# Loading an expert's down weights from ACT's queue and its gate and up weights from SyncE's, in an attention and mixture-of-experts layer

## The chip, the cores and the metric

One NeuronCore of one Trainium2 chip runs the whole program. The metric is the device time of one execution in microseconds (us). The kernel before has a median of 1457.14 us over three runs (1456.4 to 1460.1).

## What is computed

Two sequences of 1024 tokens with 512 features pass through a modulated attention layer (16 heads, causal), and then through a modulated feed-forward layer, all in fp32. The change touches only the feed-forward part:

```python
logits = x @ gate_w.T; scores = softmax(logits)
topk_w, topk_idx = top_k(scores, 6)            # 64 experts, 6 per token
buf = tokens sorted by expert, at most 128 per expert
g = silu(einsum('ech,ehf->ecf', buf, w_gate))  # h = 512, f = 352
u = einsum('ech,ehf->ecf', buf, w_up)
d = einsum('ecf,efh->ech', g * u, w_down)
y = for each token the sum of topk_w * its rows of d
y = y + silu(x @ sh_gate.T) * (x @ sh_up.T) @ sh_down.T   # shared expert, 704 wide
out = x1 + gb * y
```

## The kernel before

The program is written out by hand for each engine. SyncE (SP), GpSimd (POOL), TensorE (PE), ScalarE (ACT) and VectorE (DVE) each run their own list in order and meet at semaphores. The attention part takes the first half of the time; the gating and the first shared passes follow; the routed stage runs from about 843 to 1400 us of the span.

**Order of the work.** The feed-forward part is a list of items (`order`): 16 tiles of 128 tokens for the shared expert, in two passes (halves) each, and 64 routed experts in one pass each. Nine shared tiles come first, four more are spread between the routed experts (one after each 13 experts or so), and three come last. `passes` numbers the passes n, and item m of a routed expert has its number e.

**A routed pass on the engines.** PE does for pass n: the gate product `half(n, 0)` (L1061), the transposes of the hidden rows of the pass before (`turn_hidden`, L1080), the transposes of the next item's token rows (`turn_rows`, L1050), the up product `half(n, 1)` (L1061, which raises `u_mm`), and the down product of the pass before (`down`, L1101). ACT does silu (L1285), the upper part of the hidden rows (L1277), the copy of the next token rows (L1263) and the upper part of the down weights (`wd_hi`, L1294). DVE does the lower part of the hidden rows (L1662), the weighting of the result of pass n - 2 (L1684, L1689), gate times up (L1716) and the lower part of the down weights (`wd_lo`, L1720).

**Weights.** One buffer `wbuf` holds the weights of an expert: 1408 KB gate and up (`gu_of`) and 704 KB down (`wd_of`, in two DMAs of 512 and 192 KB). There are WB = 3 buffers. SP loads all three pieces (`load_weights`, L507 to L512), and they count on one semaphore `w_in`. For expert e of 3 and above SP first waits until expert e - 3 has done its up product (`u_mm`) and until DVE has read its down weights (`wd_lo`). PE waits for `w_in` ahead of the gate product, and ACT ahead of `wd_hi`.

**Token rows in and out.** POOL issues both. `gather` (L525) fetches the 128 token rows of an item from DRAM into one of XB = 6 buffers `xe` by an indirect DMA. An expert's result is added into `out` in DRAM by an indirect DMA with an add (L809), the scatter. Since two experts may add to the same token, POOL waits ahead of each scatter until the scatter before it has landed (`added`). Its list for item m is: gather of item m + 6, wait for the result `d_out` of m, wait for scatter m - 1, scatter m. So a late scatter makes the next gathers late as well.

Of the kernel before, what the change touches and what calls it, by code (L numbers as in the profile page):

```python
# [22 lines left out]
P = 128  # L23
# [10 lines left out]
KD = D // P  # L34
# [10 lines left out]
FC = -(-F // P)  # L45
# [37 lines left out]
def build(nc, x, wqkv, bqkv, wo, bo, gatew, wgu, wd, shgu, shd, c, wmod, out):  # L83
# [11 lines left out]
    with ExitStack() as ctx:  # L95
# [376 lines left out]
        xt_mm = sem("xt_mm")  # L472
        w_in = [sem(f"w_in{u}") for u in range(WB)]
        out_base = [sem(f"out_base{it}") for it in range(NGRP)]
# [31 lines left out]

        def load_weights(sp, buf, gu_rows, wd_rows, done):  # L507

            sp.dma_start(gu_of(buf), gu_rows.rearrange("p (k f) -> p k f", k=KD)).then_inc(done, 16)
            sp.dma_start(wd_of(buf)[:, 0:FC - 1, :],  # L510
                         wd_rows[0:(FC - 1) * P, :].rearrange("(k p) d -> p k d", p=P)).then_inc(done, 16)
            sp.dma_start(wd_of(buf)[0:FR, FC - 1, :], wd_rows[(FC - 1) * P:F, :]).then_inc(done, 16)  # L512

# [70 lines left out]
        with nc.Block() as block:  # L584
            @block.sync
            def _(sp):
# [116 lines left out]
                for q in range(HALVES):  # L703
                    load_weights(sp, sh_raw[q], shgu[q], shd[q], sh_in)
                    sp.wait_ge(sh_in, 48 * (q + 1))
                load_weights(sp, wbuf[0], wgu[0], wd[0], w_in[0])
                store_x1(2)
# [8 lines left out]
                for e in range(1, E):  # L716
                    if e == WB:
                        for u in range(2):
                            sp.wait_ge(placed[u], NGRP // 2 * GT * TOPK * 16)
                        sp.dma_start(slots[:, :, :], slot_dram.rearrange("(p e) w -> p e w", e=E))\  # L720
                            .then_inc(slots_in, 16)
                    if e >= WB:
                        sp.wait_ge(u_mm, last_unit[routed_item[e - WB]] + 1)
                        sp.wait_ge(wd_lo, e - WB + 1)
                    load_weights(sp, wbuf[e % WB], wgu[e], wd[e], w_in[e % WB])

# [90 lines left out]
            def _(pe):  # L817
# [291 lines left out]
                for n, (m, q) in enumerate(passes):  # L1109
                    kind, e = item(m)  # L1110
                    if kind == "routed":
                        pe.wait_ge(w_in[e % WB], (e // WB + 1) * 48)
                    else:
# [16 lines left out]
            def _(act):  # L1130
# [150 lines left out]
                for n, (m, q) in enumerate(passes):  # L1281
# [7 lines left out]
                    if kind == "routed":  # L1289
                        if e >= 2:  # L1290
                            act.wait_ge(d_mm, last_unit[routed_item[e - 2]] + 1)
                        act.wait_ge(w_in[e % WB], (e // WB + 1) * 48)
                        for rows, ks in FULL_AND_REST:
# [474 lines left out]
```

## Time and profile before

| what | value |
|---|---|
| median of 3 runs | 1457.14 us |
| profiled execution, its own time | 1456.2 us |
| span of that execution | 1454.4 us |
| PE busy | 1353.3 us (93%) |
| DVE / ACT / POOL busy | 838.9 / 593.2 / 399.0 us |
| granted TensorE clock, mean | 0.980 |
| longest share of the chain that ended last | the scatter's DMAs, 28% |

The page divides the span in 40 slices of some 36 us. The routed stage fills the slices from the 24th on. "Busy" is time in which an instruction was under way; what an engine waits for ahead of an instruction is in the waits. A landing time is from the issue of a DMA to its last byte.

### The profile page before, as it was taken

To read this page: it belongs to the slowest core of one execution; us is meant where nothing else is said; L and a number is where in the kernel's file an instruction comes from. 1 tells how busy PE (TensorE), PEld (TensorE's weight loads), DVE (VectorE), ACT (ScalarE), POOL (GpSimd) and SP (SyncE) were. 2 spreads that over 40 slices of the span, in tenths; PEclk is the share of its full clock that TensorE was granted. 3 is DMA by queue.
4 is the path that set the end of the run, shared out by engine and by line. 5 is a ranking of instruction groups with operands and counts; after the bars stand their busy time and mean duration, and the time that the engine had idled before them with its cause. 6 is when DMAs were issued, how large, how long until landed. Compare 5 with 4: busy or idle time off the path is not lost. (4 is left out here: it accounts for less than half of the span.)

```text
span 1454.4 us, 25335 instructions
## 1 busy us (share of the span) xinstructions
PE 1353.3 (93%) x8816; PEld 947.1 (65%) x8816; DVE 838.9 (58%) x1672; ACT 593.2 (41%) x1304; POOL 399.0 (27%) x364
## 2 busy tenths in 40 slices
PE   6999989998999998877789999999999899999997
PEld 3456555665666564553778877777677677777676
DVE  3556655665657565788475336656646545655562
ACT  2356656564656563532222123323323333323321
POOL 0120202011110270007826732332333223333331
PEclk9999999999999999998899999999999999999999
DMA  8672505150523296335212479989989989999952
GB/s 325 152 214 72 117 18 117 38 117 20 116 72 83 74 175 228 109 106 179 86 33 49 125 203 338 346 254 339 335 234 348 315 247 324 346 293 286 330 124 37
DMA packets 85928, 266.27 MB, mean 183 GB/s; under 512 B 14688, under 2 KB 15072, under 8 KB 76256
## 3 DMA queue, kind: packets, MB, share of 16 engines
q1 hardware_dynamic: 61776, 216.97, 45.2%
q0 software_dynamic: 24016, 47.55, 15.6%
q8 instruction: 78, 1.28, 0.4%
q14 instruction: 58, 0.48, 0.1%
HBM read 191.97 MB, written 41.58 MB: 161 GB/s over the span
## 5 line engine op out<-in xcount | busy, mean ns | idle before, releaser
L1061 PE MATMUL psum<-wbuf,arena 128*128 128x352 f32 x1024 | 324.1, 459 | 0.0
L1370 DVE TENSOR_REDUCE arena2b<-psum 128x1 f32<-128x128 f32 (+7 forms) x256 | 192.1, 753 | 145.5 <-PE psum L894 143.0
L1061 PEld LDWEIGHTS psum<-wbuf,arena 128*128 128x128 f32 x1024 | 189.0, 190 | 87.6 <-DMA wbuf<-wd 0.4
L1162 ACT ACTIVATE arena2b<-psum,arena2b 128x128 f32<-128x128 f32 (+7 forms) x256 | 190.0, 743 | 129.4 <-DVE arena2b L1370 124.6
L1285 ACT ACTIVATE arena<-psum 128x352 f32<-128x352 f32 x96 | 44.6, 465 | 469.0 <-PE psum L1061 311.2
L1662 DVE TENSOR_TENSOR guT_lo<-psum,guT_hi 128x256 fp32r<-128x256 f32 x192 | 59.3, 351 | 264.1 <-ACT guT_hi L1277 263.6
L809 POOL DMA_INDIRECT out<-arena,slot_tok x64 | 106.0, 1656 | 340.1 <-DMA out<-arena,slot_tok 278.6
L877 PE MATMUL psum<-hT,wg 128*128 128x512 f32 x384 | 185.1, 610 | 1.9 <-ACT arena2a L304 1.9
L904 PE MATMUL psum<-ident,arena2b 128*128 128x128 f32 x1152 | 174.5, 277 | 8.3 <-DVE arena2b L330 5.9
L892 PE MATMUL psum<-ks,qs 128*128 128x512 f32 (+3 forms) x384 | 151.9, 454 | 12.8 <-issue 7.0
L330 ACT COPY arena2b<-psum 128x512 f32<-128x512 f32 (+2 forms) x192 | 101.9, 531 | 99.0 <-PE psum L904 97.9
L904 PEld LDWEIGHTS psum<-ident,arena2b 128*128 128x128 f32 x1152 | 123.8, 141 | 15.8 <-DVE arena2b L330 8.7
L338 POOL CAST arena2a<-arena2a 128x512 fp32r<-128x512 f32 x28 | 17.1, 610 | 403.1 <-ACT arena2a L304 334.9
L769 POOL DMA_INDIRECT slot_dram<-entry,dest_u x96 | 103.4, 1077 | 54.1 <-issue 28.1
L1720 DVE TENSOR_TENSOR wd_lo<-wbuf,wd_hi 128x1024 fp32r<-128x1024 f32 (+1 forms) x128 | 116.3, 950 | 0.0
L877 PEld LDWEIGHTS psum<-hT,wg 128*128 128x128 f32 x384 | 67.7, 194 | 56.9 <-issue 53.1
L892 PEld LDWEIGHTS psum<-ks,qs 128*128 128x128 f32 x384 | 64.5, 191 | 59.7 <-issue 48.1
L1294 ACT CAST wd_hi<-wbuf 128x1024 fp32r<-128x1024 f32 (+1 forms) x128 | 101.0, 846 | 0.0
L330 DVE COPY arena2b<-psum 128x128 f32<-128x128 f32 (+3 forms) x192 | 92.5, 482 | 11.0 <-PE psum L904 10.8
L1066 PE MATMUL psum<-sh_hi,xeT_hi 128*128 128x352 f32 x256 | 88.4, 345 | 6.9 <-issue 5.5
L1684 DVE SCALAR_TENSOR_TENSOR arena<-psum,arena,rowsB 128x512 f32<-128x512 f32 x128 | 89.4, 738 | 4.4 <-issue 4.4
L1101 PE MATMUL psum<-wd_hi,guT_hi 128*128 128x512 f32 (+1 forms) x192 | 91.7, 478 | 0.0
(161 smaller groups left out, 2155.8 us busy)
## 6 DMA issues: line engine op xcount, KB each, us to landing
wbuf<-wgu SPq DMA_DIRECT2D x64, 1408.0 KB, 7.7
wbuf<-wd SPq DMA_DIRECT2D x64, 512.0 KB, 8.5
qs<-arena2a SPq DMA_DIRECT2D x124, 128.0 KB, 2.4
ks<-arena2a SPq DMA_DIRECT2D x124, 128.0 KB, 2.4
wbuf<-wd SPq DMA_DIRECT2D x64, 192.0 KB, 11.1
wm<-wmod SPq DMA_DIRECT2D x6, 1024.0 KB, 13.9
xs<-x SPq DMA_DIRECT2D x4, 1024.0 KB, 12.7
out<-boga POOLq DMA_DIRECT2D x32, 128.0 KB, 11.4
```

What stands on the lines that cost most here:

```text
L330: ins = nc.scalar.copy(dst, src) if mine == 0 else nc.vector.tensor_copy(dst, src)
L769: pool.indirect_dma_start(out=slot_dram, out_offset=bass.IndirectOffsetOnAxis(ap=dest_u[it % 2][:, t, k:k + 1], axis=0), in_=entry[it % 2] ...
L809: pool.indirect_dma_start(out=out, out_offset=bass.IndirectOffsetOnAxis(ap=slot_tok[:, t:t + 1], axis=0), in_=dsc[m % AB], in_offset=None, ...
L877: last = nc.tensor.matmul(psum[:, p_bank(r, p), :], wg[:, k * 3 + part, :], hT[:, k, b * S + n * GN:b * S + (n + 1) * GN], start=(k == 0), ...
L892: nc.tensor.matmul(s[:, a:e], qs[b][:, h, i * P:(i + 1) * P], ks[b][:, h, a:e], start=True, stop=(e < w))
L904: last = nc.tensor.transpose(psum[:, BANKS[m % 2], (j - j0) * P:(j - j0 + 1) * P], prob[:, n % 4, j * P:(j + 1) * P], ident[:, :])
L1061: last = nc.tensor.matmul(psum[:, 2 + up, 0:F], xeT[m % 2][:, k, :], gu_of(wbuf[e % WB])[:, k, cols], start=(k == 0), stop=(k == KD - 1))
L1101: last = nc.tensor.matmul(psum[:, d_bank(m), :], guT_parts[n % 2][x][0:w, k, :], parts[y][0:w, k, :], start=(q == 0 and k == 0 and (x, y) ...
L1162: nc.scalar.activation(prob[:, n % 4, 0:w], s_bank(n)[:, 0:w], ACT.Exp, bias=low[:, i % 2, h:h + 1], scale=-1.0, accum_out=den[:, i % 2, h ...
L1294: i_ = nc.scalar.copy(wd_parts[e % 2][0][0:rows, ks, :], wd_of(wbuf[e % WB])[0:rows, ks, :])
L1370: nc.vector.tensor_reduce(low[:, i % 2, h:h + 1], s_bank(n)[:, 0:(i + 1) * P], AX_X, ALU.min)\
L1720: i_ = nc.vector.tensor_tensor(wd_parts[e % 2][1][0:rows, ks, :], wd_of(wbuf[e % WB])[0:rows, ks, :], wd_parts[e % 2][0][0:rows, ks, :].bi ...
```

## The change

The down weights of experts 3 to 63 leave SP's list and go into ACT's. Gate and up weights count on `gu_in`, down weights on `wd_in`. SP waits only for `u_mm` ahead of a gate and up load. ACT issues the down load of expert e + 2 in the pass of expert e, behind the copy of the next token rows and ahead of `wd_hi` of expert e, and waits there for `wd_lo` of expert e - 1, whose part of the buffer it overwrites. PE waits for `gu_in` alone and ACT for `wd_in` alone. The loads of experts 0 to 2 and of the shared expert stay on SP.

```diff
-        w_in = [sem(f"w_in{u}") for u in range(WB)]
+        gu_in = [sem(f"gu_in{u}") for u in range(WB)]
+        wd_in = [sem(f"wd_in{u}") for u in range(WB)]
...
-        def load_weights(sp, buf, gu_rows, wd_rows, done):
-            sp.dma_start(gu_of(buf), gu_rows.rearrange("p (k f) -> p k f", k=KD)).then_inc(done, 16)
-            sp.dma_start(wd_of(buf)[:, 0:FC - 1, :],
-                         wd_rows[0:(FC - 1) * P, :].rearrange("(k p) d -> p k d", p=P)).then_inc(done, 16)
-            sp.dma_start(wd_of(buf)[0:FR, FC - 1, :], wd_rows[(FC - 1) * P:F, :]).then_inc(done, 16)
+        def load_gu(eng, buf, gu_rows, done):
+            eng.dma_start(gu_of(buf), gu_rows.rearrange("p (k f) -> p k f", k=KD)).then_inc(done, 16)
+        def load_wd(eng, buf, wd_rows, done):
+            eng.dma_start(wd_of(buf)[:, 0:FC - 1, :],
+                          wd_rows[0:(FC - 1) * P, :].rearrange("(k p) d -> p k d", p=P)).then_inc(done, 16)
+            eng.dma_start(wd_of(buf)[0:FR, FC - 1, :], wd_rows[(FC - 1) * P:F, :]).then_inc(done, 16)
...
                     if e >= WB:
                         sp.wait_ge(u_mm, last_unit[routed_item[e - WB]] + 1)
-                        sp.wait_ge(wd_lo, e - WB + 1)
-                    load_weights(sp, wbuf[e % WB], wgu[e], wd[e], w_in[e % WB])
+                    load_gu(sp, wbuf[e % WB], wgu[e], gu_in[e % WB])
+                    if e < WB:
+                        load_wd(sp, wbuf[e % WB], wd[e], wd_in[e % WB])
...
-                        pe.wait_ge(w_in[e % WB], (e // WB + 1) * 48)
+                        pe.wait_ge(gu_in[e % WB], (e // WB + 1) * 16)
...
                         if e >= 2:
                             act.wait_ge(d_mm, last_unit[routed_item[e - 2]] + 1)
-                        act.wait_ge(w_in[e % WB], (e // WB + 1) * 48)
+                        if e and e - 1 + WB < E:
+                            act.wait_ge(wd_lo, e)
+                            load_wd(nc.scalar, wbuf[(e - 1) % WB], wd[e - 1 + WB], wd_in[(e - 1) % WB])
+                        act.wait_ge(wd_in[e % WB], (e // WB + 1) * 32)
```

On ACT, in the routed stage, a pass of the kernel before has these rows (`arena4` holds silu's result, `arena5` the token rows, L1294 is the upper part of the down weights):

```order
L1285 ACTIVATE arena4_103<-psum 128x352 [waits gu_out,g_mm]
L1277 CAST guT_hi1_108<-psum 128x256 [waits d_mm,gt_mm]
L1277 CAST guT_hi1_108<-psum 96x128
L1263 COPY arena5_110<-psum 128x512 [waits u_mm,xt_mm]
L1294 CAST wd_hi0_111<-wbuf2_71 128x1024 [waits w_in2,d_mm]
L1294 CAST wd_hi0_111<-wbuf2_71 96x512
```

and the same pass of the changed kernel these:

```order
L1292 ACTIVATE arena4_103<-psum 128x352 [waits gu_out,g_mm]
L1284 CAST guT_hi1_108<-psum 128x256 [waits d_mm,gt_mm]
L1284 CAST guT_hi1_108<-psum 96x128
L1270 COPY arena5_110<-psum 128x512 [waits u_mm,xt_mm]
L514 DMA wbuf1_70<-wd 128x2x512 [waits wd_lo,d_mm]
L516 DMA wbuf1_70<-wd 96x512
L1304 CAST wd_hi0_111<-wbuf2_71 128x1024 [waits wd_in2]
L1304 CAST wd_hi0_111<-wbuf2_71 96x512
```

Two DMA issues stand ahead of the two casts, 122 of them in all; nothing else moved on ACT. On SP, from the load of the slots on, the kernel before has

```order
L720 DMA slots<-slot_dram 128x128 [waits placed1,placed0]
L509 DMA wbuf_69<-wgu 128x2816 [waits wd_lo,u_mm]
L510 DMA wbuf_69<-wd 128x2x512
L512 DMA wbuf_69<-wd 96x512
L509 DMA wbuf_70<-wgu 128x2816 [waits wd_lo,u_mm]
```

and the changed kernel

```order
L726 DMA slots<-slot_dram 128x128 [waits placed1,placed0]
L510 DMA wbuf_69<-wgu 128x2816 [waits u_mm]
L510 DMA wbuf_70<-wgu 128x2816 [waits u_mm]
L510 DMA wbuf_71<-wgu 128x2816 [waits u_mm]
L510 DMA wbuf_69<-wgu 128x2816 [waits u_mm]
```

SP's wait for `wd_lo` and the two down loads of each expert are gone from it. POOL, PE and DVE keep their lists.

## Rows read from the trace of the kernel before

**Rows 1.** The page: busy time of PE, and DMA busy share in 40 slices.
```profile
PE 1353.3 (93%) x8816; PEld 947.1 (65%) x8816; DVE 838.9 (58%) x1672; ACT 593.2 (41%) x1304; POOL 399.0 (27%) x364
DMA  8672505150523296335212479989989989999952
```

**Rows 2.** Waits of all engines from 843 to 1400 us: total, times, longest.
```profile
POOL out L809 <- DMA out<-arena,slot_tok: 259.4, 47, 8.2
...
PEld psum L1050 <- DMA xe<-h_dram,slot_tok: 14.4, 12, 1.8
...
PEld psum L1050 <- DMA xe<-h_dram: 3.4, 3, 1.2
...
PEld psum L1061 <- DMA wbuf<-wd: 0.4, 1, 0.4
```

**Rows 3.** Waits of SP's own queue in the same stretch.
```profile
SPq L724 <- DVE wd_lo L1720: 456.3, 61, 21.6
```

**Rows 4.** Timeline of SP: start us, us, line, what is issued.
```profile
1021.37 0.33 SPq L509 DMA_DIRECT2D wbuf<-wgu  x1
...
1028.96 0.33 SPq L509 DMA_DIRECT2D wbuf<-wgu  x1
1029.33 0.44 SPq L510 DMA_DIRECT2D wbuf<-wd  x1
1029.81 0.47 SPq L512 DMA_DIRECT2D wbuf<-wd  x1
```

**Rows 5.** The chain that ended last: start us, us, what.
```profile
1065.10 8.14 DMA out<-arena,slot_tok
...
1074.08 4.88 DMA out<-arena,slot_tok
1079.05 0.53 issue
1079.80 4.88 DMA out<-arena,slot_tok
```

**Rows 6.** Instructions of L809 in five stretches: count, then min/median/max ns, first and last start.
```profile
L809 POOL DMA_INDIRECT out<-arena,slot_tok x10: 1570/1587/2084, 871.1 to 952.5; - x10
...
L809 POOL DMA_INDIRECT out<-arena,slot_tok x10: 1568/1588/2072, 988.6 to 1074.1; - x10
...
L809 POOL DMA_INDIRECT out<-arena,slot_tok x9: 1562/1579/2183, 1110.2 to 1183.9; - x9
...
L809 POOL DMA_INDIRECT out<-arena,slot_tok x10: 1568/1588/1976, 1230.2 to 1307.7; - x10
...
L809 POOL DMA_INDIRECT out<-arena,slot_tok x5: 1556/1571/2477, 1344.7 to 1381.4; - x5
```

**Rows 7.** Timeline around one routed pass: PE, DVE and ACT.
```profile
1023.70 2.53 PE L1061 MATMUL psum<-wbuf,arena 128*128 128x352 f32 x8
...
1024.39 1.58 ACT L1294 CAST wd_hi<-wbuf 128x1024 fp32r<-128x1024 f32 x2
...
1027.07 1.82 DVE L1720 TENSOR_TENSOR wd_lo<-wbuf,wd_hi 128x1024 fp32r<-128x1024 f32 x2
...
1030.72 0.47 ACT L1285 ACTIVATE arena<-psum 128x352 f32<-128x352 f32 x1 [4.75 <-PE psum L1061]
...
1031.49 0.60 ACT L1263 COPY arena<-psum 128x512 f32<-128x512 f32 x1
```

**Rows 8.** The page: DMA issues, KB each, median us to landing.
```profile
wbuf<-wgu SPq DMA_DIRECT2D x64, 1408.0 KB, 7.7
wbuf<-wd SPq DMA_DIRECT2D x64, 512.0 KB, 8.5
...
wbuf<-wd SPq DMA_DIRECT2D x64, 192.0 KB, 11.1
```

**Rows 9.** Landing times of all weight loads from 843 to 1400 us.
```profile
DMA to landing us min/median/max: 6.5/8.5/13.6
```

**Rows 10.** Windows: DMA share and GB/s (last two), with and without routed loads throughout.
```profile
960.00:985.00 25.00, 25.00 (x105) 17.68 (x104) 11.14 (x19) 8.49 (x18) 10.97 (x8) 1.00 0.83 242
985.00:1075.00 90.00, 87.96 (x393) 65.58 (x391) 54.12 (x92) 30.88 (x67) 26.88 (x19) 1.00 0.98 322
```

**Rows 11.** The page: DMA queues, packets, MB, share of 16 engines' span.
```profile
q1 hardware_dynamic: 61776, 216.97, 45.2%
q0 software_dynamic: 24016, 47.55, 15.6%
```

More of the change, by code:

```diff
@@ L703, in _ @@
                 for q in range(HALVES):
-                    load_weights(sp, sh_raw[q], shgu[q], shd[q], sh_in)
+                    load_gu(sp, sh_raw[q], shgu[q], sh_in)
+                    load_wd(sp, sh_raw[q], shd[q], sh_in)
                     sp.wait_ge(sh_in, 48 * (q + 1))
-                load_weights(sp, wbuf[0], wgu[0], wd[0], w_in[0])
+                load_gu(sp, wbuf[0], wgu[0], gu_in[0])
+                load_wd(sp, wbuf[0], wd[0], wd_in[0])
                 store_x1(2)
```

## The prediction

> **What bounds the kernel.** I read the page first: PE is busy 93% of the span, and in the routed stage, from the 24th slice on, the DMA engines are busy nearly all the time [rows 1]. So two resources are near their end there, and the question is what PE still waits for. The waits from 843 to 1400 us answer it [rows 2]. For weights PE waited once, 0.4 us. For token rows `xe` it waited 15 times, 14.4 + 3.4 = 17.8 us. Nothing else stops it for long. The longest waits of SP, 456 us for `wd_lo` [rows 3], are those of a queue that is early; they cost nothing.
>
> Why are the token rows late? The chain of waits shows it. From 871 to 1381 us it is a row of scatters, each waiting until the one before has landed. Beside weight loads one takes about 8 us (8.14 at 1065.10), without them 4.88 [rows 5]. The start of one to the start of the next is 0.85 us longer than that (1079.80 - 1074.08 = 5.72). In the five stretches with loads the starts are 81.4 us apart over 9 steps, 85.5 over 9, 73.7 over 8, 77.5 over 9 and 36.7 over 4 [rows 6]: together 354.8 / 39 = 9.10 us a step. PE needs less for an expert: SP's issues, which follow it, come 1028.96 - 1021.37 = 7.59 us apart where PE does not wait [rows 4]. So the POOL chain falls behind by 1.5 us per expert, catches up at the four shared tiles, and after some eight experts PE stands waiting for a gather that POOL issued late. The bound in this stage is PE plus 17.8 us of waiting that the scatter's landing time makes.
>
> **The change, part by part.**
>
> *SP waits for less.* `u_mm` of an expert rises when the up product ends, 1023.70 + 2.53 = 1026.2 [rows 7]; SP issued the gate and up load at 1028.96, after `wd_lo` (1027.07 + 1.82 = 1028.9) [rows 4, 7]. That load now goes out some 2.6 us earlier. PE waited 0.4 us for weights in all, so being earlier brings at most 0.4 us. I take 0. The cover is the pair of further buffers.
>
> *122 DMA issues on ACT, 61 experts by two.* On SP one took 0.44 and 0.47 us [rows 4], so ACT works 0.9 us more per expert. It idles 4.75 us ahead of each silu [rows 7], so nothing of it reaches silu. The casts `wd_hi` behind them end at 1024.39 + 1.58 + 0.9 = 1026.9 in place of 1026.0, and DVE takes their result at 1027.07 [rows 7]: 0.2 us are left. If the issues took 1.2 us more than that, DVE's `wd_lo` would be 1 us later, and nobody would notice: PE uses it a pass later, and SP no longer waits for it. The copy of the token rows, for which PE does wait, stands ahead of the issues. Cost 0. The wait for `wd_lo` of the expert before has long been met there (1028.9 against 1032.1). Behind it in ACT's list stand the casts and silu; it would hurt only if DVE were 3 us late.
>
> *Down weights are loaded later.* They went out at 1029.33 and 1029.81; now ACT reaches them at 1031.49 + 0.60 = 1032.1 [rows 4, 7], 2.8 us later, and across a shared tile by its two passes more. They are needed by ACT's cast two passes later, 15 us on. Landing took 8.5 us at the median for the larger piece, 11.1 for the smaller, 13.6 at the most [rows 8, 9]. So 1.4 us are left at the worst, and behind that ACT's 4.75 us. Cost 0.
>
> *The scatter's company.* This is the term that decides, and no row of before shows it: all weight loads ran through one hardware queue (q1) beside POOL's software queue (q0) [rows 11]. The change makes it two hardware queues beside POOL's. Bytes stay the same; the DMA engines are busy for 0.98 of a stretch with loads and 0.83 of one with a shared tile [rows 10], so more overlap cannot make the loads cheaper; it can only change whose packets go first. The queue q1 moved 216.97 MB in 45.2% of 16 x 1454.4 us, that is 20.6 bytes per ns and engine [rows 11]; a 2 KB row of down weights takes 0.1 us of an engine. A scatter has 128 rows, eight for each of 16 engines if they are spread evenly (an estimate). If each of the eight lets one row of the new queue go ahead that it did not meet before, a scatter takes 8 x 0.1 = 0.8 us longer. That is the upper end, with down weights in flight all the time. From the other side: a scatter that is issued while gate and up rows are moving had the down rows queued behind them in the same queue; now they come some 5.9 us after them (1032.1 against 1026.2), in a queue of their own, and it could save as much: -0.8 us. Down rows are a third of the weight bytes and need 704 KB / 16 / 20.6 = 2.1 us of each 7.59, or 28% of the time [rows 8, 11]. I take 28% of the upper end, 0.2 us longer per scatter, since the new order also puts the down load (1032.1) just 1.7 us ahead of the next gate and up load (1026.2 + 7.59 = 1033.8): the scatter then meets both at once, and before it met one.
>
> In the first stretch PE does not wait yet, so its 9 steps only use up the lead; the other 30 steps count: 30 x 0.2 = 6 us. At the ends, 39 x 0.8 = 31 us longer, or all of the waiting gone, -17.8 us.
>
> The Trainium skill bears on this term, in "DMA: Bandwidth & Descriptors", section "Queues, rings and completion order": SP and ACT each own a row of rings on the same 16 engines, and each engine goes round between the rows that have work. 
>
> **Sum.** 1456.2 us (the profiled execution's own time; its span is 1454.4) + 0 + 0 + 0 + 6 = 1462.2, say 1462 us. The median of the runs shown is 0.9 us above that execution, which is inside the error of any of these terms. Some 0.3%, or 4.4 us, is what a measurement of this kernel can tell from no change.
>
> **Rivals.**
>
> *No change (0.33).* The queues are all served by the same engines, which are full either way, and the scatter's wait changes by less than 0.1 us: 30 x 0.1 = 3 us, so 1453 to 1460 us. For it: the DMA share of 0.98, and that PE waits for no weights. Against it: POOL's chain is so near the bound that small shifts show. It is also what comes out if SP's and ACT's issues end in one queue after all. The same page of the Trainium skill, section "Issuing engines are not separate DMA queues", has it that issuing from several engines saves the issuing time alone; by that rule the time would stay at 1456.
>
> *Faster (0.25).* The loads are spread over the period: gate and up at 1026.2, down at 1032.1, in place of 2.1 MB at once at 1028.96. A scatter issued between the two finds less queued ahead of it. If that takes 0.4 us off each of the 30 steps, 12 us of PE's 17.8 us of waiting go: 1444 us; the end is 1456.2 - 17.8 = 1438. It decides in the loaded stretches, from the point at which a step takes less than 9.0 us. For it: without loads a scatter takes 4.88 us and with them 8.14 [rows 5], so there are 3.3 us to win. Against it: the bytes per period are the same, and the engines have only about 2% free in such a stretch [rows 10].
>
> *Much slower (0.10, a part of my forecast's side).* Each scatter meets both loads nearly all the time: 30 x 0.6 = 18 us, 1474 us and above; or down weights land after more than 15 us, and ACT's cast holds up silu.
>
> **Chances.** Forecast (scatter 0.15 us or more slower, 1461 to 1474 us) 0.32, much slower 0.10, no change 0.33, faster 0.25. Slower by over 0.3% is thus 0.42, within it 0.33, faster by over 0.3% 0.25. Taken as one case, slower is the likeliest, and its centre is 1462. The range for 8 in 10 leaves out the lower part of faster (0.10) and the upper part of much slower (0.08): 1445 to 1475 us. Cases of both signs are in it; the forecast's own range is 1460 to 1474.
>
> **What the profile after would show.** Right: ACT with DMA issues of some 0.45 us each, silu's idle time shorter by 0.9 us, gate and up issued some 0.1 us after the up product; PE without a wait for `gu_in`, and the starts of the scatter 9.3 us apart in the loaded stretches, with 20 us or more of waiting for `xe`. Wrong: steps of under 9 us with less waiting for `xe` (faster), a wait of ACT's cast or of PE for weights (my covers do not hold), or issues on ACT of well over 0.5 us. The forecast falls with the sign of the scatter's step.

## The result, and the profile after

The changed kernel is faster. Its median is 1440.59 us over four runs (1439.88 to 1441.45), beside 1456.77 us for four runs of the kernel before on the same chip (1455.25 to 1460.1): ratio 0.989, with a 95% interval of 0.9844 to 0.9936. The prediction was 1462 us, and slower was its likeliest side, so it was wrong in sign. The time lies below the range (1445 to 1475).

The page of the changed kernel. Its columns are those of [rows 1, 8, 11]; silu is now L1292, the gate and up products L1068, the turning of token rows L1057, the scatter L816.

```profile
PE 1355.2 (94%) x8816; PEld 952.6 (66%) x8816; DVE 839.3 (58%) x1672; ACT 597.9 (42%) x1304; POOL 388.6 (27%) x364
...
DMA  8672505150514295416221459989989999999952
...
q1 hardware_dynamic: 38352, 172.98, 36.4%
q0 software_dynamic: 24016, 47.55, 15.7%
q10 hardware_dynamic: 23424, 43.98, 9.1%
...
PE 85%; DVE 7%; issue 4%; ACT 2%; DMA 1%; POOL 0%; DVEq 0%; SPq 0%; ACTq 0%; POOLq 0%
...
wbuf<-wgu SPq DMA_DIRECT2D x64, 1408.0 KB, 8.8
wbuf<-wd ACTq DMA_DIRECT2D x61, 512.0 KB, 5.6
...
wbuf<-wd ACTq DMA_DIRECT2D x61, 192.0 KB, 9.1
```

The reader is to see three things. The down loads really run in a queue of their own: q1 is lighter by 23,424 packets and 43.98 MB against [rows 11], and q10 has exactly these. Nothing was saved in transfers: 36.4% + 9.1% = 45.5% of the engines' time, where q1 alone had 45.2%, and the row of DMA shares is again at eight or nine tenths through the routed stage. And the chain that ended last has changed its nature: DMAs are 1% of it, where the scatter's DMAs were 28%. PE is 85% of it.

The waits of all engines from 843 to 1400 us (line waited for: us in total, times, longest), to be read beside [rows 2]:

```profile
POOL out L816 <- DMA out<-arena,slot_tok: 242.2, 48, 7.7
...
ACT wd_hi L1304 <- issue: 49.4, 61, 1.4
...
DVE wd_lo L1730 <- ACT wd_hi L1304: 2.8, 10, 0.4
...
PEld psum L1057 <- DMA xe<-h_dram,slot_tok: 1.1, 1, 1.1
```

PE waited once for token rows, 1.1 us, where it had waited 15 times, 17.8 us [rows 2]. For weights PE waits nowhere. That one wait has nothing to do with the scatters, as it lies ahead of the first routed one (872.2); the kernel before has a like one, which falls just outside of its window:

```profile
844.92 0.42 PEld L1057 LDWEIGHTS psum<-ident,xe 128*128 128x128 f32 x4 [1.07 <-DMA xe<-h_dram,slot_tok]
```

```profile
842.25 0.45 PEld L1050 LDWEIGHTS psum<-ident,xe 128*128 128x128 f32 x4 [2.53 <-DMA xe<-h_dram,slot_tok]
```

So behind the scatters PE waited 17.8 us before and not at all now. From the first routed silu to the last the stage took 586.5 us before and takes 568.9 now, 17.6 less: the waiting is the whole gain. The spans, 1454.4 and 1438.0 us, are 16.4 apart, since the stage of the changed kernel begins 1.1 us later.

The scatters of the same five stretches as in [rows 6], one row for each (count, min/median/max ns, first and last start):

```profile
L816 POOL DMA_INDIRECT out<-arena,slot_tok x10: 1570/1587/1890, 872.2 to 949.9; - x10
...
L816 POOL DMA_INDIRECT out<-arena,slot_tok x10: 1568/1582/1632, 984.5 to 1055.6; - x10
...
L816 POOL DMA_INDIRECT out<-arena,slot_tok x9: 1559/1574/1998, 1094.9 to 1165.7; - x9
...
L816 POOL DMA_INDIRECT out<-arena,slot_tok x10: 1568/1588/1889, 1207.4 to 1287.3; - x10
...
L816 POOL DMA_INDIRECT out<-arena,slot_tok x5: 1556/1628/2025, 1320.5 to 1358.6; - x5
```

That is 77.7, 71.1, 70.8, 79.9 and 38.1 us, together 337.6 us for 39 steps, or 8.66 us a step, where [rows 6] gave 9.10. The chain of scatters took 354.8 - 337.6 = 17.2 us less. It is not evenly spread: 14.4 us of it lie in the second stretch, and the last two stretches are 3.8 us longer together than before. The landing times of all scatters from 843 to 1400 us, before and after, show the same direction:

```profile
DMA to landing us min/median/max: 4.7/7.9/10.9
```

```profile
DMA to landing us min/median/max: 4.8/7.1/10.2
```

My reading is that no stretch any longer falls behind PE by more than the lead with which it begins; before, PE's waits lay in the later part of each stretch (from 1039, 1131, 1273 and 1373 us). A step that is 8.66 - 7.59 = 1.07 us longer than PE's pass loses 9.6 us over nine experts, and one of 9.10 loses 13.6. The mean step is not the whole account, though: the fourth stretch is longer than before and yet PE no longer waits in it.

Where the loads now stand, in the timeline around a routed pass (start, us, engine, line, what; in brackets the idle time before it):

```profile
1000.23 1.58 POOL L816 DMA_INDIRECT out<-arena,slot_tok  x1 [4.87 <-DMA out<-arena,slot_tok]
...
1001.45 0.46 ACT L1292 ACTIVATE arena<-psum 128x352 f32<-128x352 f32 x1 [3.57 <-PE psum L1068]
...
1002.01 2.53 PE L1068 MATMUL psum<-wbuf,arena 128*128 128x352 f32 x8
...
1002.27 0.38 ACTq L514 DMA_DIRECT2D wbuf<-wd  x1
...
1002.68 1.12 ACTq L516 DMA_DIRECT2D wbuf<-wd  x1
...
1003.84 1.57 ACT L1304 CAST wd_hi<-wbuf 128x1024 fp32r<-128x1024 f32 x2 [1.02 <-issue]
...
1004.57 7.92 SPq L510 DMA_DIRECT2D wbuf<-wgu  x2
...
1005.45 1.82 DVE L1730 TENSOR_TENSOR wd_lo<-wbuf,wd_hi 128x1024 fp32r<-128x1024 f32 x2
...
1008.20 1.57 POOL L816 DMA_INDIRECT out<-arena,slot_tok  x1 [5.01 <-DMA out<-arena,slot_tok]
```

Gate and up go out as the up product ends (1002.01 + 2.53 = 1004.54), and down weights 2.3 us ahead of that. Seen from the gate and up load before it, which SP issued at 996.99, the down load is 5.3 us behind. The two scatters are 1008.20 - 1000.23 = 7.97 us apart.

### The profile page after: what moved, and what is told of

It is laid out like the page before. It is cut to its first block, busy times and chain, and to the rows that moved or that the text cites. A ratio compares the mean times of both kernels' runs of the same rounds, so it can differ in the third digit from the quotient of the medians.

```text
span 1438.0 us, 25274 instructions
## 1 busy us (share of the span) xinstructions
PE 1355.2 (94%) x8816; PEld 952.6 (66%) x8816; DVE 839.3 (58%) x1672; ACT 597.9 (42%) x1304; POOL 388.6 (27%) x364
## 3 DMA queue, kind: packets, MB, share of 16 engines
q1 hardware_dynamic: 38352, 172.98, 36.4%
q10 hardware_dynamic: 23424, 43.98, 9.1%
## 4 chain that ended last, share of the span: by engine, by line
PE 85%; DVE 7%; issue 4%; ACT 2%; DMA 1%; POOL 0%; DVEq 0%; SPq 0%; ACTq 0%; POOLq 0%
PE psum L1068 21%; PE psum L1108 14%; PE psum L884 12%; PE psum L1073 8%; PE psum L911 8%; PE psum L899 6%; PE psum L924 5%; PE psum L1057 2%; PE psum L974 2%; PE psum L1087 2%; DVE arena2b L1380 1%; PE psum L988 1%; PE psum L901 1%; PE psum L831 1%; PE psum L932 1%
## 5 line engine op out<-in xcount | busy, mean ns | idle before, releaser
L1068 PE MATMUL psum<-wbuf,arena 128*128 128x352 f32 x1024 | 324.0, 459 | 0.0
L1068 PEld LDWEIGHTS psum<-wbuf,arena 128*128 128x128 f32 x1024 | 189.1, 190 | 87.3
L1292 ACT ACTIVATE arena<-psum 128x352 f32<-128x352 f32 x96 | 44.5, 463 | 416.0 <-PE psum L1068 256.4
L816 POOL DMA_INDIRECT out<-arena,slot_tok x64 | 104.8, 1637 | 328.5 <-DMA out<-arena,slot_tok 247.1
L899 PE MATMUL psum<-ks,qs 128*128 128x512 f32 (+3 forms) x384 | 150.9, 452 | 13.6 <-issue 7.8
L1304 ACT CAST wd_hi<-wbuf 128x1024 fp32r<-128x1024 f32 (+1 forms) x128 | 100.4, 832 | 49.4 <-issue 49.4
## 6 DMA issues: line engine op xcount, KB each, us to landing
out<-boga POOLq DMA_DIRECT2D x32, 128.0 KB, 11.2
```

Of the source, the lines that this page charges most:

```text
L816: pool.indirect_dma_start(out=out, out_offset=bass.IndirectOffsetOnAxis(ap=slot_tok[:, t:t + 1], axis=0), in_=dsc[m % AB], in_offset=None, ...
L899: nc.tensor.matmul(s[:, a:e], qs[b][:, h, i * P:(i + 1) * P], ks[b][:, h, a:e], start=True, stop=(e < w))
L1068: last = nc.tensor.matmul(psum[:, 2 + up, 0:F], xeT[m % 2][:, k, :], gu_of(wbuf[e % WB])[:, k, cols], start=(k == 0), stop=(k == KD - 1))
```

## The experiments

Changed are three things at once: the queue of the down loads, the moments of both loads, and the semaphore, which was one for an expert's weights and is now two. The two semaphores are in every version but e4 and e12; before the change, what they could save is the 0.4 us for which PE waited for weights [rows 2]. I name a version by its queues and by two moments. The gate and up load is **late** if it waits for `wd_lo` as before, **early** if for `u_mm` alone (2.6 us sooner), **latest** if another 3.3 us later than late. The **spacing** is the time from a gate and up load to the down load behind it, read from the timeline around 1000 us. The theories in the expectations are: A, spacing shortens the scatter's wait, because less stands queued at once; B, the second queue itself helps; C, the earlier gate and up load helps; D, two hardware queues in use at the same time slow the scatter (my forecast's mechanism); E, only the block of bytes issued together counts; L, loads that go out later against PE's pass cost time; P, only their phase in the pass counts.

The table has all versions. "Wait" is PE's waiting for `xe` from 843 to 1400 us in the one profiled run. "Step" is the mean distance between starts of neighbouring scatters, taken over those between 6.6 and 13 us, some 45 in each kernel (52 and 53 in the two with two targets). From 843 us on the wait can hold the one at the start of the stage, which lies between 842 and 850 us in every trace and takes 1.1 to 3.3 us; it is all that the changed kernel, e5 and e9 have, and in the kernel before, e4, e8 and e13 it is outside of the window.

| version | queues | gate and up | spacing, us | median, us (before, same chip) | ratio (95% interval) | wait, us | step, us |
|---|---|---|---|---|---|---|---|
| before | 1 | late | 0.4 | 1456.77 | 1 | 17.8 | 8.99 |
| e3_old_moment_two_queues | 2 | late | 0 | 1465.51 (1457.63) | 1.0087 (1.0051 to 1.0124) | 29.6 | 9.06 |
| e12_down_first_one_queue | 1 | late | down 1.0 ahead | 1469.91 (1457.37) | 1.0094 (1.0061 to 1.0126) | 26.5 | 8.99 |
| e6_gu_held | 2 | late | 2.6 | 1455.44 (1455.81) | 1.0016 (0.9977 to 1.0055) | 16.7 | 8.87 |
| e14_both_late_one_queue | 1 | late | 4.9 | 1451.87 (1458.71) | 0.9953 (0.9915 to 0.9991) | 9.1 | 8.81 |
| e10_both_late_spaced | 2 | late | 5.0 | 1448.28 (1457.37) | 0.9928 (0.9899 to 0.9957) | 13.0 | 8.75 |
| e13_both_latest_spaced | 2 | latest | 4.3 | 1454.89 (1458.71) | 0.9963 (0.9928 to 0.9998) | 14.6 | 8.86 |
| e1_early_gu_one_queue | 1 | early | 2.65 | 1447.12 (1457.63) | 0.9943 (0.9906 to 0.998) | 11.2 | 8.82 |
| e7_down_in_same_pass | 2 | early | 2.7 | 1450.33 (1455.81) | 0.9981 (0.9941 to 1.0021) | 7.7 | 8.75 |
| e2_spaced_one_queue | 1 | early | 5.9 | 1446.43 (1457.63) | 0.9922 (0.9893 to 0.995) | 9.8 | 8.83 |
| the changed kernel | 2 | early | 5.3 | 1440.59 (1456.77) | 0.989 (0.9844 to 0.9936) | 1.1 | 8.57 |
| e5_changed_again | 2 | early | 5.3 | 1445.48 (1455.81) | 0.9926 (0.9892 to 0.996) | 3.3 | 8.34 |
| e8_down_behind_casts | 2 | early | 5.3 | 1443.56 (1455.81) | 0.9933 (0.9905 to 0.9961) | 1.6 | 8.61 |
| e11_down_at_next_gu | 2 | early | with the next gate and up | 1451.55 (1457.37) | 0.9975 (0.9936 to 1.0014) | 6.4 | 8.68 |
| e4_two_targets | 1 | late | 0.4 | 1448.56 (1457.63) | 0.9948 (0.9921 to 0.9975) | 0 | 7.71 |
| e9_changed_two_targets | 2 | early | 5.3 | 1440.98 (1457.37) | 0.9882 (0.982 to 0.9944) | 1.8 | 7.58 |

The runs of one version spread over some 10 to 20 us from execution to execution, and so do those of the kernel before (1446.7 to 1463.4 in 29 runs beside e3). A difference under some 0.4% between two rows is therefore open, and one profile is one draw: e10's took 1454.21 us, its slowest execution, and e11's 1446.8. I read the table by its ratios. They are estimated from all executions and not from the two medians, and can differ from the quotient of these by 0.3% (e3: 1.0087, its medians alone 1.0054). The mean step does not rank the versions: e12 has the step of the kernel before and 8.7 us more waiting.

### One queue, gate and up earlier (e1_early_gu_one_queue)

```diff
                         sp.wait_ge(u_mm, last_unit[routed_item[e - WB]] + 1)
+                    load_gu(sp, wbuf[e % WB], wgu[e], gu_in[e % WB])
+                    if e >= WB:
                         sp.wait_ge(wd_lo, e - WB + 1)
-                    load_weights(sp, wbuf[e % WB], wgu[e], wd[e], w_in[e % WB])
+                    load_wd(sp, wbuf[e % WB], wd[e], wd_in[e % WB])
```

> SyncE issues all weights as before, but gate and up as soon as the up product is done (2.6 us earlier than before) and the down weights at the old moment. Theory A (spacing: the time is won because the down load comes 5.9 us after the gate and up load, so that a scatter issued behind the gate and up rows no longer has down rows queued ahead of it): the down load is still only 2.6 us behind, while gate and up rows are moving, so little changes: scatter steps 8.8 to 9.1 us in loaded stretches, waiting for xe 10 to 18 us, 1450 to 1457 us. Theory B (the second hardware queue itself makes the scatter faster): 1455 to 1459 us. Theory C (the earlier gate and up load is what counts): waiting for xe under 2 us, 1440 to 1443 us.

Ratio 0.9943. Some half of the gain or more comes without ACT's queue, with one queue as before. PE's waiting for `xe` fell from 17.8 to 11.2 us although it had waited for weights only 0.4 us.

### One queue, spaced as in the changed kernel (e2_spaced_one_queue)

To e1 it adds a wait of SP ahead of the down load, so that this goes out at the moment of the changed kernel:

```diff
                         sp.wait_ge(wd_lo, e - WB + 1)
+                        sp.wait_ge(xt_out, routed_item[e - WB + 1] + 2)
```

> All weights from SyncE in one queue, but at the moments of the changed kernel: gate and up when the up product is done, down weights when ACT has copied the next token rows. Theory A (spacing): as the changed kernel, 1440 to 1443 us, scatter steps near 7.7 us, waiting for xe under 2 us. Theory B (second queue): the gain is gone, 1454 to 1459 us, steps near 9 us. Theory C (early gate and up): 1440 to 1443 us.

Ratio 0.9922, not to be told from e1, and 0.3% at most from the changed kernel's two measurements (0.989 and 0.9926). ACT's queue is therefore not needed for most of the gain. What it may add, 0 to 5 us, these runs do not settle. The profiles leave room for it: PE waits 9.8 us for `xe` in e2, and 1.1, 3.3 and 1.6 us in the three profiles with two queues and these moments (the changed kernel, e5 and e8).

### Two queues at the old moment (e3_old_moment_two_queues)

The queues are split (and the semaphores, as in the changed kernel), and next to nothing is moved: both loads go out when `wd_lo` is done, as in the kernel before.

```diff
                         sp.wait_ge(wd_lo, e - WB + 1)
-                    load_weights(sp, wbuf[e % WB], wgu[e], wd[e], w_in[e % WB])
+                    load_gu(sp, wbuf[e % WB], wgu[e], gu_in[e % WB])
...
                         i_.then_inc(wd_hi, 1)
+                        if e + WB < E:
+                            act.wait_ge(wd_lo, e + 1)
+                            load_wd(nc.scalar, wbuf[e % WB], wd[e + WB], wd_in[e % WB])
```

> Two queues, but the moments of the kernel before: SyncE waits for wd_lo ahead of gate and up, ACT issues the down weights at the end of the pass, when wd_lo of the same expert is done, within 1 us of the gate and up load. Theory A (spacing): no gain, 1454 to 1460 us, steps near 9 us, waiting for xe 12 us or more. Theory B (second queue): 1440 to 1446 us. Theory C (early gate and up): 1454 to 1460 us.

Ratio 1.0087, slower. The timelines of ACT and SP show the two loads 0.05 us apart, down weights first:

```profile
999.82 0.42 ACTq L514 DMA_DIRECT2D wbuf<-wd  x1
...
1000.27 0.55 ACTq L516 DMA_DIRECT2D wbuf<-wd  x1
```

```profile
999.87 0.33 SPq L510 DMA_DIRECT2D wbuf<-wgu  x1
```

Its waits show where the time went:

```profile
PEld psum L1058 <- DMA xe<-h_dram,slot_tok: 26.8, 21, 2.8
...
PEld psum L1058 <- DMA xe<-h_dram: 2.8, 3, 1.4
```

29.6 us in place of 17.8. The time is near what I had forecast of the changed kernel. The mechanism is shown in part only: PE waits longer for token rows, but the scatters themselves are not slower in this profile. Their step is 9.06 us (8.99 before), and their median landing time is 7.8 us (7.9 before). Nor does e3 prove that the second queue is the cause, since the down load now also goes out 0.05 us ahead of gate and up and not 0.4 us behind, and e12 below shows that the order alone can cost as much. The Trainium skill bears on it: in "DMA: Bandwidth & Descriptors", section "Queues, rings and completion order", each DMA engine takes turns between the rows with work. The ratio of this run, 1.0087, agrees with the direction of that rule; the step of its scatters does not show it. The section "Issuing engines are not separate DMA queues" of the same page has it that several issuing engines save the issuing time alone; here the same bytes at nearly the same moments from two engines cost 0.9% more.

### The scatters set free (e4_two_targets)

The scatters go in turn into `out` and into a second tensor, so that each waits for the last but one. The rows of every second routed item are thus left out of `out`.

```diff
-                        for i in range(settled, m):
+                        upto = m - 1 if kind == "routed" == item(m - 1)[0] else m
+                        for i in range(settled, upto):
...
-                            out=out, out_offset=bass.IndirectOffsetOnAxis(ap=slot_tok[:, t:t + 1], axis=0),
+                            out=(out, other)[m % 2], out_offset=bass.IndirectOffsetOnAxis(ap=slot_tok[:, t:t + 1], axis=0),
```

> The kernel before with its loads untouched, but a routed scatter adds alternately into out and into a second tensor in DRAM, so that POOL waits for the scatter before the last one only; the rows of every second item are left out of the result. If the whole gain is the waiting for xe behind the chain of scatters, this kernel also loses it: no waiting for xe, 1438 to 1442 us. If the changed kernel gained something else as well, this one stays above 1445 us.

PE's waiting for `xe` is gone in the window of the table, and still only 9 us are gained (0.9948). The waits name what is late next:

```profile
PEld psum L1063 <- DMA wbuf<-wd: 11.2, 11, 1.9
```

PE waits ahead of the gate product for weights, since the one semaphore of the kernel before also counts the down weights, which land last (the two pieces after 10.7 and 12.7 us at the median here). The cover in "PE waits for weights 0.4 us" was thin. How much of the 11.2 us the kernel before hid behind its waiting for `xe` stays open, as two scatters under way at a time also slow what runs beside them: the down pieces landed after 8.5 and 11.1 us before, and the scatters, 7.9 us there, take 11.1 us here.

### The changed kernel with the same freedom (e9_changed_two_targets)

The same edit in the changed kernel; again the rows of every second routed item are left out.

> The changed kernel with the alternating targets of e4 (every second routed item's rows are left out of the result). If PE alone bounds the routed stage once the scatter chain is loose and the loads are spaced, the stage has no waiting for xe nor for weights and the time is that of the best runs of the changed kernel, 1438 to 1443 us: nothing further is to be won there. If weights are late as in e4 (11 us of waiting for them), 1445 us or more.

1440.98 us, and the scatter's step is 7.58 us, PE's own pass. PE waits 1.8 us for `xe` and nowhere for weights:

```profile
ACT wd_hi L1306 <- DMA wbuf<-wd: 27.7, 9, 5.0
...
PEld psum L1059 <- DMA xe<-h_dram,slot_tok: 1.8, 1, 1.8
```

ACT's casts do wait for down weights here, 27.7 us in all, and PE does not feel it. With the scatter chain free nothing is gained on the changed kernel: it stands at PE's own time in this stage. No wait for weights remains, where e4 has 11.2 us; whether it is the split semaphore or the moments that does it was not told apart.

### The changed kernel again (e5_changed_again)

The kernel unchanged, beside e6, e7 and e8.

> The changed kernel unaltered, beside the other three on one chip, since the runs of the kernel before spread over 1447 to 1463 us and single runs of two kernels can mislead. Both theories: 1440 to 1444 us, no waiting for xe to speak of (under 4 us).

0.9926, with 10 runs from 1439.17 to 1453.02 us. The gain stands; its size lies between 0.7% and 1.1% by the two measurements. Part of the spread is ahead of the routed stage: in this profile the stage begins 6.7 us later (858.6 in place of 852.0) and then takes the same 568.9 us from the first routed silu to the last (586.5 in the kernel before). The 3.3 us of waiting are again one wait, at 850.0.

### Gate and up held back (e6_gu_held)

```diff
                         sp.wait_ge(u_mm, last_unit[routed_item[e - WB]] + 1)
+                        sp.wait_ge(wd_lo, e - WB + 1)
                     load_gu(sp, wbuf[e % WB], wgu[e], gu_in[e % WB])
```

> The changed kernel, but SyncE waits for wd_lo ahead of gate and up again: the down load now comes 3.1 us behind the gate and up load and 4.5 us ahead of the next (changed kernel: 5.8 and 1.8). Theory A (what counts is how long after the gate and up load the down load comes): between the changed kernel (1441) and the two-queue kernel with old moments (1465): 1446 to 1456 us. Theory D (what counts is that two hardware queues do not hold work at the same time, in either order): gate and up rows move for some 4 us, so the two overlap for a part: 1446 to 1456 us as well. Theory C (the early gate and up load is the gain): 1456 us or more.

The whole gain is gone: 1.0016. PE waits 16.7 us for `xe`. One wait of SP, for something that comes 2.6 us later, costs 10 us, and no wait of PE for weights shows it. The edit has two effects at once: gate and up are late, and since the down load stays where it was, the spacing falls from 5.3 to 2.6 us. e7 restores the early moment and e10 the spacing.

### Down weights 2.7 us behind (e7_down_in_same_pass)

ACT loads the down weights of e + 3 behind its own casts in the pass of e, in place of those of e + 2 a pass later.

```diff
-                        if e and e - 1 + WB < E:
-                            act.wait_ge(wd_lo, e)
-                            load_wd(nc.scalar, wbuf[(e - 1) % WB], wd[e - 1 + WB], wd_in[(e - 1) % WB])
...
                         i_.then_inc(wd_hi, 1)
+                        if e + WB < E:
+                            act.wait_ge(wd_lo, e + 1)
+                            load_wd(nc.scalar, wbuf[e % WB], wd[e + WB], wd_in[e % WB])
```

> The changed kernel, but ACT issues the down load at the end of the pass, when wd_lo of the same expert is done: 2.7 us behind the gate and up load, 4.9 us ahead of the next. Theories A and D: 1446 to 1460 us, scatter steps 8.8 us or more. Theory C: 1440 to 1444 us.

0.9981: between e6 (1.0016) and e5 (0.9926) on the same chip. At a spacing of 2.6 us the early gate and up load is worth 5 us (1455.44 to 1450.33), and at the early moment another 2.6 us of spacing is worth 5 us more (1450.33 to 1445.48). The intervals of neighbours overlap; only the two steps together are clear of noise.

### The issues behind the casts (e8_down_behind_casts)

The issue block stands behind the casts in ACT's list in place of ahead of them.

> The changed kernel, but ACT issues the down load behind the casts of the same pass instead of ahead of them, 1.6 us later: 7.4 us behind one gate and up load and at the very moment of the next. Theory A (distance behind the gate and up load counts): as the changed kernel, 1440 to 1443 us. Theory D (two hardware queues with work at once make the scatter slower): as the two-queue kernel with old moments, 1458 to 1467 us, waiting for xe 20 us or more.

The load did not move, as its timeline shows:

```profile
999.82 0.60 ACT L1270 COPY arena<-psum 128x512 f32<-128x512 f32 x1
999.93 0.38 ACTq L514 DMA_DIRECT2D wbuf<-wd  x1
...
1000.30 1.06 ACT L1301 CAST wd_hi<-wbuf 128x1024 fp32r<-128x1024 f32 x1
1000.34 0.49 ACTq L516 DMA_DIRECT2D wbuf<-wd  x1
...
1002.18 0.33 SPq L510 DMA_DIRECT2D wbuf<-wgu  x1
```

The issues at 999.93 and 1000.34 lie ahead of and beside the casts (from 1000.30) that stand in front of them in the list, 2.25 us ahead of the next gate and up load, as in the changed kernel. The time is the changed kernel's too (1443.56 beside e5's 1445.48). So this run does not test the moment. It tests the first cost of my sum: without the gap of 0.8 us at the mean ahead of the casts the time is the same.

### Down weights at the next gate and up load (e11_down_at_next_gu)

To e8 it adds `act.wait_ge(u_mm, n + 1)` ahead of the down load, which really moves it.

> The changed kernel, but ACT issues the down load when the up product of the pass is done, which is the moment of SyncE's next gate and up load: 7.5 us behind one and together with the next, in two queues. It is what e8 was meant to be. Theory A (distance behind the gate and up load): 1441 to 1446 us. Theory D (two hardware queues with work at the same time): like e3, 1460 to 1467 us, waiting for xe over 20 us.

Both loads go out together again (SP at 1001.06, ACT at 1001.12), at the early moment. 0.9975, slower than the changed kernel and faster than e3 with the same coincidence at the late moment (1.0087, intervals apart). The early moment of both loads is worth about 1.1% here. ACT's casts waited 16.2 us for these later down weights, and PE did not feel it.

### Both late, spaced (e10_both_late_spaced)

To e11 it adds SP's wait for `wd_lo`, as in e6.

> Two queues; gate and up held until wd_lo as in the kernel before, and the down load issued by ACT when the up product of the same pass is done: 4.9 us behind the gate and up load, 2.7 us ahead of the next, so the spacing of the changed kernel, but all of it 2.7 us later against PE's pass. Theory A (distance behind the gate and up load): 1441 to 1448 us. Theory C (the gate and up load itself must be early against PE's pass): 1453 to 1460 us, as e6.

0.9928. With gate and up late throughout, the down load's moment alone takes two queues from 1.0087 (0 us) over 1.0016 (2.6 us) to 0.9928 (5.0 us). So moving the down load alone gives a gain like e5's, with gate and up late. Spacing and the down load's own place in PE's pass change together in these three, so which of the two it is they do not tell.

### The order exchanged in one queue (e12_down_first_one_queue)

```diff
-            sp.dma_start(gu_of(buf), gu_rows.rearrange("p (k f) -> p k f", k=KD)).then_inc(done, 16)
...
             sp.dma_start(wd_of(buf)[0:FR, FC - 1, :], wd_rows[(FC - 1) * P:F, :]).then_inc(done, 16)
+            sp.dma_start(gu_of(buf), gu_rows.rearrange("p (k f) -> p k f", k=KD)).then_inc(done, 16)
```

> The kernel before with the two loads exchanged on SyncE: down weights first, gate and up right behind them, one queue, old moment. Theory A in its literal form (the scatter must not find down rows queued behind gate and up rows): 1443 to 1449 us. Theory E (what counts is that all weights of an expert stand in one block of some 6 us of DMA work, whatever its order): 1454 to 1460 us, as the kernel before.

1.0094, slower than either side foresaw. The same three DMAs, the same queue, the same 1.4 us of issuing, only the order exchanged:

```profile
1001.02 0.38 SPq L509 DMA_DIRECT2D wbuf<-wd  x1
1001.44 0.53 SPq L511 DMA_DIRECT2D wbuf<-wd  x1
1002.01 0.43 SPq L512 DMA_DIRECT2D wbuf<-wgu  x1
```

Down weights are here far behind the last gate and up load (6.6 us), and yet it does not help. Theory A in its literal form, "the down load must be long behind a gate and up load", falls: a down load close ahead of the next one is no better than one close behind the last. E falls too, as the block is the same. Gate and up go out 1.0 us later in it than in the kernel before; by e3 and e11, where 2.6 us went with 1.1%, that may be a part of the cost. Why the order costs 12 us stays open.

### Later still, and late in one queue (e13_both_latest_spaced, e14_both_late_one_queue)

e13 holds gate and up until `xt_out` of the next pass and the down load until `wd_lo` of that pass; e14 holds gate and up for `wd_lo` on SP and the down load, in the same queue, for the next `u_mm`.

> Two queues and the spacing of e10, but all loads another 2.6 us later against PE's pass: gate and up wait until ACT has copied the next token rows of the following pass (5.3 us after the up product), the down load goes out at the end of ACT's pass (5.0 us behind the gate and up load). Theory L (the later the loads of a stretch stand against PE's pass, the later their last burst ends and the fewer scatters are through when PE needs the token rows): 1450 to 1462 us, more waiting for xe than e10's 13 us. Theory P (only the phase between loads and PE's pass counts, which comes round every 7.59 us): no order is foreseen, and 1446 us or less would speak for it.

> The one-queue partner of e10: SyncE issues gate and up at wd_lo, as before the change, and the down load 4.9 us behind it, when the up product of the next pass is done. If moment, spacing and number of queues add up: between the kernel before (1457) and e2 (1446, early and spaced), 1449 to 1454 us. If the earliness brought e2's whole gain: 1455 us or more; if the spacing alone: 1447 us or less.

e13 gave 0.9963, in L's direction: two queues go from 0.989 and 0.9926 (early, spacing 5.3 us) over 0.9928 (late, 5.0) to 0.9963 (latest, 4.3). The intervals of neighbours overlap, and e13's spacing came out shorter than the 5.0 us foreseen, so that is a trend and not more. The moments of e13, gate and up from SP and down from ACT:

```profile
995.97 0.33 SPq L510 DMA_DIRECT2D wbuf<-wgu  x1
...
1000.29 0.38 ACTq L514 DMA_DIRECT2D wbuf<-wd  x1
```

e14 gave 0.9953: in one queue, too, a later down load alone is worth something against the kernel before, clear of noise by a narrow margin.

## Why the prediction was wrong, step by step

**What bounds the kernel: right.** 17.8 us of PE's waiting for `xe`, behind the chain of scatters, were all that stood above PE's own time. The changed kernel has none of it left, its stage is 17.6 us shorter, and e9, with the chain set free, is no faster. That PE waited only 0.4 us for weights did not mean that their cover was thick: e4 has 11.2 us.

**"SP waits for less": the step missed.** I took 0, since being earlier could bring at most the 0.4 us that PE waited for weights. That looks at the load's own consumer only. The load's moment also decides beside which scatters it runs. Taken back alone, it costs 10 us (e6 against e5); at equal spacing the early moment is worth 1.1% if both go out together (e3 to e11), 5 us at a spacing of 2.6 us (e6 to e7, intervals overlapping), and 0 to 0.4% at 5 us (e10, 0.9928, to e5 and the changed kernel, 0.9926 and 0.989). Its worth at most, by my reading of the waits, should have been 17.8 us and not 0.4.

**"122 DMA issues on ACT": right.** They took 0.38 and 0.5 to 1.4 us each (the forecast had 0.44 and 0.47), and the casts began 0.8 us later at the mean and 1.4 at most (49.4 us in 61 times). DVE waited 2.8 us in all, PE nothing, and e8 without the gap has the same time.

**"Down weights are loaded later": right as to its cost.** They land in 5.6 and 9.1 us at the median, sooner than before, and no wait for them shows in the changed kernel. The cover is thin all the same: ACT's casts wait for them 27.7 us in e9 and 16.2 in e11.

**"The scatter's company": the step that failed.** I took +0.2 us per scatter, 6 us in all. Measured are -0.44 us per step (9.10 to 8.66 over the same 39), a median landing time of 7.1 us in place of 7.9, and all 17.8 us of PE's waiting behind the scatters gone. I reasoned that the scatter "then meets both at once", because the down load goes out 1.7 us ahead of the next gate and up load. It does so (2.3 us ahead in the trace), and since its pieces land after 5.6 and 9.1 us, both loads really are in flight together for a part of each period. The scatters came out faster even so, hence the sign of this term was wrong. With both loads out at the same moment the kernel is slower by 8 us (e3, by the medians), but the scatter's step there is 9.06 against 8.99: not even e3 shows the 0.2 us per scatter that I took. The term left out what the moments do: one queue at nearly the new moments brings most of the gain (e2), and two queues at the old moments bring a loss (e3). Of the two bounds that I gave, +31 and -17.8, I took the sign of the upper one from a share of time and let the lower one go. It was the lower one that came to its end in the profile. The sign that I had named for being wrong, steps of under 9 us with less waiting for `xe`, is what the profile shows.

**The rivals.** "Faster" (0.25) named what happened, with the place, the price of 0.4 us per step and the floor of 1438 us; it expected 1444. Its reason, that a scatter "issued between the two finds less queued ahead of it", fits e3, e6 and e10, but is not the whole: in e12 the same bytes go out at once as before the change, only in the other order, and that costs 0.9%. What the runs support is less: with the gate and up load first, a later down load is better (e3, e6, e10), and both loads earlier in PE's pass is better when they go out together (e3 to e11); for the other spacings the intervals overlap. Why the moment in the pass counts was argued only: a burst of loads that ends sooner lets the next scatters through before PE needs their rows. "No change" fell by its interval, and "much slower" has its like in e3 and e12, from other edits than this one.

**The range.** It left out the lower part of "faster", and the kernel came to lie there. The floor of that case, 1438 us, stood in the working; a case with 0.25 whose floor is known deserves it inside the range.

## What to carry to other kernels

Where one engine's chain of small, waiting DMAs sets the bound beside saturated bulk loads, give the moment of each bulk load a term of its own in the sum, and bound its price by the waiting that the chain causes, not by the waiting for the load. In this kernel it paid to send each bulk load when its part of the buffer was free, with a semaphore of its own and apart from the other, and it cost 0.9% to send two at the same late moment from two queues; in another kernel that is to be tried. Ahead of a forecast of such a change ask for each load separately: beside which waiting DMAs does it now run?

## What was unexpected in the hardware

- A DMA issue in ACT's list behind two casts went out before they ran (999.93 against 1000.30 in e8), where its semaphores allowed it. In the list ahead of the casts it made a gap of 0.4 to 1.4 us before them. So placing the issue "behind" compute did not delay it here; a wait for a semaphore did (e11).
- The same loads at moments that differ by 0.4 us at most, from two hardware queues in place of one, cost 0.9% (ratio 1.0087; medians 1457.63 and 1465.51 us).
- Exchanging the order of a 1408 KB load and a 704 KB load in one queue cost 0.9% (1457.37 to 1469.91 us), with equal bytes. No run shows why.
- The DMA share from 860 to 1420 us is 0.93 and the rate 297 GB/s in both the kernel before and the changed one, with PE busy 545.95 and 560.00 of the 560 us. The busy share of the DMA engines said nothing of the gain.

The windows of 860 to 1420 us, of the changed kernel and of the one before (sum, then PE, PEld, DVE, ACT and POOL busy, granted clock, DMA share, GB/s):

```profile
860.00:1420.00 560.00, 560.00 (x2504) 420.70 (x2503) 328.93 (x559) 199.24 (x423) 179.59 (x135) 1.00 0.93 297
```

```profile
860.00:1420.00 560.00, 545.95 (x2405) 404.24 (x2404) 323.50 (x549) 190.66 (x412) 185.82 (x133) 1.00 0.93 297
```
